# The closing rows, gates and edge sums of a four-layer graph network, done in run order in two stages

**Profiler page.** One profiled execution on the slowest core, in us unless ns is written; L12 is line 12 of the kernel. 1 busy time (PEld: TensorE's weight loads), 2 busy tenths in 40 slices (PEclk: granted clock), 3 DMA queues, 4 the chain that ended last, 5 costly groups with the idle time before them and its releaser, 6 DMA issues. The chain is left out here.

```text
span 5310.2 us, 60074 instructions
## 1 busy us (share of the span) xinstructions
PE 2481.9 (47%) x14585; PEld 2303.4 (43%) x14585; DVE 3477.5 (65%) x11669; ACT 2238.1 (42%) x5422; POOL 3097.9 (58%) x2653
## 2 busy tenths in 40 slices
PE   3775666588688764333330004765510001444364
PEld 3665656588687653223220003755510001443364
DVE  6885555577678666656656885555547883555685
ACT  3663222122478654424432324655525663444300
POOL 3555777655455128738637854888842225777377
PEclk9999777788888755555555555777865555666665
DMA  6996777688778534448865763444446884445453
GB/s 188 307 303 215 226 228 231 199 282 285 220 234 249 158 114 136 127 123 183 201 202 106 161 167 98 97 98 97 88 108 228 298 311 161 121 121 120 105 156 105
DMA packets 691272, 949.97 MB, mean 179 GB/s; under 512 B 427910, under 2 KB 457488, under 8 KB 690924
## 3 DMA queue, kind: packets, MB, share of 16 engines
q1 hardware_dynamic: 401420, 508.90, 30.3%
q0 software_dynamic: 122560, 193.74, 18.9%
q10 hardware_dynamic: 166944, 243.50, 12.5%
HBM read 514.73 MB, written 433.74 MB: 179 GB/s over the span
## 5 line engine op out<-in xcount | busy, mean ns | idle before, releaser
L1308 POOL DMA_INDIRECT gat_G<-gt,IDR x588 | 792.3, 1348 | 434.2 <-POOLq L75 204.0
L998 POOL DMA_INDIRECT a_gcn_G<-h,IDX x392 | 405.3, 1034 | 359.6 <-PE ps L1068 200.5
L2090 PE MATMUL ps<-ident,gate_R 128*96 128x128 f32 x392 | 89.9, 422 | 867.7 <-DMA gate_R<-hy,IDX 867.7
L2072 POOL DMA_INDIRECT gate_R<-hy,IDX x392 | 405.7, 1035 | 132.6 <-issue 122.0
L2090 PEld LDWEIGHTS ps<-ident,gate_R 128*96 128x96 f32 x392 | 74.9, 199 | 879.3 <-issue 575.9
L1051 ACT ACTIVATE a_gcn_DG<-ident,META 128x128 f32<-128x128 f32 x588 | 181.0, 388 | 647.1 <-DVE a_gcn_S L1029 646.7
L1066 PE MATMUL ps<-a_gcn_S,a_gcn_G 128*96 128x128 f32 x1176 | 284.0, 332 | 219.0 <-DVE a_gcn_S L1029 93.5
L1806 POOL DMA_INDIRECT res<-att_O,IDR x196 | 321.3, 1639 | 96.7 <-issue 56.4
L508 POOL DMA_INDIRECT find_S<-search,find_kc x196 | 199.5, 1018 | 225.5 <-DVE find_kc L502 173.8
L1385 PE MATMUL ps<-ident,gat_N 128*96 128x128 f32 x392 | 96.8, 424 | 481.5 <-DVE gat_N L1361 481.5
L1066 PEld LDWEIGHTS ps<-a_gcn_S,a_gcn_G 128*96 128x96 f32 x1176 | 208.7, 210 | 223.4 <-issue 120.3
(11 more groups left out here) (430 smaller groups left out, 9114.1 us busy)
## 6 DMA issues: line engine op xcount, KB each, us to landing
hx<-r_h_XH ACTq DMA_DIRECT2D x56, 672.0 KB, 4.5
h<-r_h_O ACTq DMA_DIRECT2D x112, 336.0 KB, 4.3
a_gcn_DR<-in_dst_lin SPq DMA_DIRECT2D x84, 448.0 KB, 7.3
hy<-r_out_HY ACTq DMA_DIRECT2D x56, 672.0 KB, 3.0
nr<-gat_N SPq DMA_DIRECT2D x84, 364.0 KB, 4.3
res<-zero_zero SPq DMA_DIRECT2D x85, 350.0 KB
gt<-r_gt_O ACTq DMA_DIRECT2D x56, 364.0 KB
gt<-gat_O SPq DMA_DIRECT2D x56, 364.0 KB, 2.9
```

Source lines behind the costliest of these rows:

```text
L998: po.indirect_dma_start(out=G[:, k, c, :], out_offset=None, in_=table, in_offset=bass.IndirectOffsetOnAxis(ap=rows_of[:, n * C + c:n * C + ...
L1308: po.indirect_dma_start(out=G[:, b, c, :], out_offset=None, in_=table, in_offset=bass.IndirectOffsetOnAxis(ap=index[:, n * C + c:n * C + c ...
L2072: po.indirect_dma_start(out=R[:, k, s * C + c, :], out_offset=None, in_=d["hy"], in_offset=bass.IndirectOffsetOnAxis(ap=g["IDX"][:, column ...
```

**Starting point.**

| what | value |
|---|---|
| median of 3 runs | 5316.47 us (5306.24 to 5323.17) |
| the profiled execution's own time | 5311.92 us |
| its span in the profile | 5310.2 us |
| VectorE busy | 3477.5 us (65%) |
| GpSimd busy | 3097.9 us (58%) |
| TensorE busy | 2481.9 us (47%) |
| ScalarE busy | 2238.1 us (42%) |
| DMA | 949.97 MB, mean 179 GB/s |

**Computes.**

```python
exp_s = exp(clip(einsum('ehd,ehd->eh', q, k), -10, 10))        # third layer, by edge
norms = segment_sum(exp_s, rows, nvar)[rows]
res = segment_sum((exp_s / (norms + 1e-08))[:, :, None] * v, rows, nvar).reshape(nvar, d)
x = x + (h + res)
h = maximum(layernorm(x), 0.0)
# fourth layer, also by edge
concat = concatenate([h[src], h[dst], edge_attr], axis=-1)     # 96 + 96 + 64
gated = sigmoid(concat @ W_e + b_e) * softplus(concat @ W_n + b_n)
h_new = segment_sum(gated, dst, n)
x = x + (h + h_new / clip(segment_sum(ones, dst, n), 1.0, None)[:, None])
```

**Patch.** The four closing passes become two stages in which edges are always in run order. The first, `tail_rows` beside `node_rows`, goes over the 28 edge chunks from the last to the first and over the nodes in double chunks. Node rows are normalised and go straight to the output, with two of their operations on GpSimd. Tail rows are normalised, their `x + h` is stored as `base`, and a backward scan along each partition spreads a tail's `h` over all edges of its run; this is turned and stored as columns `hdt`. In its first 21 turns GpSimd also gathers the source rows of `res` for 21 edge chunks into SBUF. The second stage, `gates`, normalises the source row of each edge from these, multiplies, forms the gates by logarithms and exponentials, sums over a run by a scan along the partition (a factor that is zero at a run's start), multiplies with reciprocal counts that the preparation now computes, adds `base`, and scatters to the output by tail; the sources of the last 7 chunks are gathered in its first 7 turns. A short chain at the end carries sums across partitions and adds them to the output. The tables `hy` and `msg3` are gone.

```diff
-        run(g, rows(g, "out_edges"))
-        run(g, rows(g, "out"))
-        run(g, gates(g))
-        run(g, aggregate(g, "edge"))
+        with nc.sbuf_tensor("RG", [P, RING * C, D + HEADS], F32) as RG:
+            g["RG"] = RG
+            run(g, tail_rows(g), node_rows(g))
+            run(g, gates(g))
...
+            v.reciprocal(g["RC"][:], Y[:, :, 0])
+            v.drain()
+            v.scalar_tensor_tensor(out=fm[:], in0=g["RC"][:], scalar=1.0, in1=g["FTM"][:], op0=ALU.mult, op1=ALU.mult,
+                                   accum_out=g["RCF"][:])
...
+RING = 21
+def node_rows(g):
...
+    def scaled(po, n):
+        k = n % 2
+        po.wait_ge(st["rb"], n + 1)
+        po.wait_ge(st["y"], max(n - 1, 0))
+        po.tensor_tensor(X[:, k].rearrange("p c (h e) -> p c h e", h=HEADS),
+                         R[:, k, :, 0:D].rearrange("p c (h e) -> p c h e", h=HEADS),
+                         over(rb[:, k].unsqueeze(3), [P, C2, HEADS, HC]), ALU.mult).then_inc(st["mu"], 1)
+    def stats(v, n):
+        k = n % 2
+        v.wait_ge(st["mu"], n + 1)
+        v.wait_ge(st["h"], max(n - 1, 0))
+        v.tensor_tensor(X[:, k], X[:, k], A[:, k], ALU.add)
+        v.drain()
+        norm_stats(v, st, X[:, k], small[:, k], S6)
...
+    def sum_y(po, n):
+        k = n % 2
+        po.wait_ge(st["h"], n + 1)
+        po.tensor_tensor(H[:, k], H[:, k], X[:, k], ALU.add).then_inc(st["y"], 1)
+    def store(sp, n):
+        sp.wait_ge(st["y"], n + 1)
+        sp.dma_start(rows_of(out, n, 0), H[:, n % 2]).then_inc(sto[n % 2], 16)
...
+    w.on("sync", (load, 0), (store, 4), after=end_sp)
+    w.on("vector", (stats, 2), (shares, 1), (shift, 2))
+    w.on("scalar", (root, 2), (apply, 2))
+    w.on("gpsimd", (sum_y, 3), (scaled, 1))
...
+def tail_rows(g):
...
+    def gather(po, n):
+        b = n % 4
+        if n >= RING:
+            return
+        if n >= 4:
+            po.wait_ge(got[b], base[f"g{b}"] + 16 * C * (n // 4))
+        for c in range(C):
+            po.indirect_dma_start(out=RG[:, n * C + c, :], out_offset=None, in_=d["res"],
+                                  in_offset=bass.IndirectOffsetOnAxis(ap=g["IDR"][:, R_SRCROW, n * C + c:n * C + c + 1], axis=0),
+                                  bounds_check=g["last_of"][RES], oob_is_err=False).then_inc(got[b], 16)
...
+    def stats(v, m):
+        k, b = m % 2, m % 3
+        v.wait_ge(ld[b], 32 * (m // 3 + 1))
+        v.wait_ge(st["ba"], max(m - 2, 0))
+        v.tensor_scalar(rb[:], R[:, b, :, D:WM], 1.0e-8, None, ALU.add)
+        v.drain()
+        v.reciprocal(rb[:], rb[:])
+        v.drain()
+        v.tensor_tensor(X[:, b].rearrange("p c (h e) -> p c h e", h=HEADS),
+                        R[:, b, :, 0:D].rearrange("p c (h e) -> p c h e", h=HEADS),
+                        over(rb[:].unsqueeze(3), [P, C, HEADS, HC]), ALU.mult)
+        v.drain()
+        v.tensor_tensor(X[:, b], X[:, b], A[:, b], ALU.add)
+        v.drain()
+        norm_stats(v, st, X[:, b], small[:, k], S6)
...
+    def apply(act, m):
+        n, k, b = chunk_of(m), m % 2, m % 3
+        act.wait_ge(st["nb"], m + 1)
+        act.wait_ge(st["sp"], max(m - 1, 0))
+        act.wait_ge(st["ba"], max(m - 1, 0))
+        act.activation(FN[:, k, :, 0:C - 1], over(F["same_next"][:, n * C:n * C + C - 1].unsqueeze(1), [P, D, C - 1]), ACT.Copy)
+        for c in range(C):
+            last = act.activation(HD[:, k, :, c], X[:, b, c, :], ACT.Relu, bias=MK[:, k, 1, c:c + 1],
+                                  scale=MK[:, k, 0, c:c + 1])
+        last.then_inc(st["h"], 1)
+    def tail_sum(po, m):
+        k, b = m % 2, m % 3
+        po.wait_ge(st["h"], m + 1)
+        po.wait_ge(sb_[k], 16 * (m // 2))
+        po.tensor_tensor(BA[:, k], X[:, b], HD[:, k].rearrange("p e c -> p c e"), ALU.add).then_inc(st["ba"], 1)
+    def spread(v, m):
+        n, k = chunk_of(m), m % 2
+        v.wait_ge(st["ba"], m + 1)
+        v.scalar_tensor_tensor(out=HD[:, k, :, C - 1], in0=SPR[:, 1 - k, :, 0], scalar=F["same_next"][:, n * C + C - 1:n * C + C],
+                               in1=HD[:, k, :, C - 1], op0=ALU.mult, op1=ALU.add)
+        v.drain()
+        v.wait_ge(st["tr"], max(2 * m - 2, 0))
+        v.tensor_tensor_scan(SPR[:, k].rearrange("p e c -> p (e c)")[:, ::-1], FN[:, k].rearrange("p e c -> p (e c)")[:, ::-1],
+                             HD[:, k].rearrange("p e c -> p (e c)")[:, ::-1], 0.0, ALU.mult, ALU.add).then_inc(st["sp"], 1)
...
+    def store(sp, m):
+        n, k = chunk_of(m), m % 2
+        sp.wait_ge(st["ba"], m + 1)
+        sp.dma_start(run_rows(d["base"], n), BA[:, k]).then_inc(sb_[k], 16)
+        sp.wait_ge(st["ht"], 2 * m + 2)
+        sp.dma_start(d["hdt"][:, n * CR:(n + 1) * CR], HT[:, k]).then_inc(sh[k], 16)
...
+    w.on("gpsimd", (tail_sum, 2), (gather, 0), before=begin_po, after=end_po)
+    w.on("vector", (stats, 1), (spread, 2), (shift, 1), before=begin_v)
+    w.on("scalar", (turned, 3), (root, 1), (apply, 1), before=begin_act)
+    w.on("tensor", (turn, 2))
...
 def gates(g):
...
+        sp.wait_ge(st["xs"], max(n - 2, 0))
+        sp.dma_start(YS[:, n % 3], run_rows(d["ys"], n)).then_inc(ld[n % 3], 16)
...
+    def load_base(sp, n):
+        sp.wait_ge(st["ob"], max(n - 2, 0))
+        sp.dma_start(BA[:, n % 3], run_rows(d["base"], n)).then_inc(lb[n % 3], 16)
...
+    def gather(po, n):
+        j = n + RING
+        if j >= ECH:
+            return
+        po.wait_ge(st["xs"], n + 1)
+        for c in range(C):
+            po.indirect_dma_start(out=RG[:, n * C + c, :], out_offset=None, in_=d["res"],
+                                  in_offset=bass.IndirectOffsetOnAxis(ap=IDR[:, R_SRCROW, j * C + c:j * C + c + 1], axis=0),
+                                  bounds_check=g["last_of"][RES], oob_is_err=False).then_inc(got[j % 4], 16)
...
+    def stats(v, n):
+        k, slot = n % 2, n % RING
+        if n >= RING:
+            v.wait_ge(got[n % 4], ready(n))
+        v.wait_ge(ld[n % 3], 16 * (n // 3 + 1))
+        v.wait_ge(st["h"], max(n - 1, 0))
+        rows_ = RG[:, slot * C:(slot + 1) * C, :]
+        v.tensor_scalar(rb[:], rows_[:, :, D:WM], 1.0e-8, None, ALU.add)
+        v.drain()
+        v.reciprocal(rb[:], rb[:])
+        v.drain()
+        v.tensor_tensor(X[:, k].rearrange("p c (h e) -> p c h e", h=HEADS),
+                        rows_[:, :, 0:D].rearrange("p c (h e) -> p c h e", h=HEADS),
+                        over(rb[:].unsqueeze(3), [P, C, HEADS, HC]), ALU.mult)
+        v.drain()
+        v.tensor_tensor(X[:, k], X[:, k], YS[:, n % 3], ALU.add).then_inc(st["xs"], 1)
+        v.drain()
+        norm_stats(v, st, X[:, k], small[:, k], S6)
+    def root(act, n):
+        k = n % 2
+        act.wait_ge(st["var"], n + 1)
+        act.activation(small[:, k, 3, :], small[:, k, 1, :], ACT.Ln, bias=g["eps_col"][:], scale=1.0 / D)
+        act.drain()
+    def inverse(act, n):
+        k = n % 2
+        act.activation(small[:, k, 2, :], small[:, k, 3, :], ACT.Exp, scale=-0.5).then_inc(st["root"], 1)
+    def shift(v, n):
+        k = n % 2
+        v.wait_ge(st["root"], n + 1)
+        v.tensor_tensor(small[:, k, 4, :], small[:, k, 0, :], small[:, k, 2, :], ALU.mult).then_inc(st["nb"], 1)
+    def apply(act, n):
+        k = n % 2
+        act.wait_ge(st["nb"], n + 1)
+        act.wait_ge(st["tr"], max(2 * n - 2, 0))
+        for c in range(C):
+            last = act.activation(H[:, k, c, :], X[:, k, c, :], ACT.Relu, bias=small[:, k, 4, c:c + 1],
+                                  scale=small[:, k, 2, c:c + 1])
...
+    def add_bias(v, n):
+        v.wait_ge(st["mm"], n + 1)
+        v.wait_ge(st["ab"], max(n - 1, 0))
+        v.tensor_tensor(ZB[:, n % 2], z, over(bias[:].unsqueeze(1), [P, C, 2 * D]), ALU.add).then_inc(st["zb"], 1)
...
+        act.wait_ge(st["zb"], n + 1)
+        act.activation(AB[:], ZB[:, k], ACT.Abs)
+        act.drain()
+        act.activation(TT[:, k], AB[:], ACT.Exp, scale=-1.0).then_inc(st["ab"], 1)
+    def logs(act, n):
+        k = n % 2
+        act.wait_ge(st["ab"], n + 1)
+        act.wait_ge(st["u"], max(n - 1, 0))
+        act.activation(LG[:, k], TT[:, k], ACT.Ln, bias=1.0).then_inc(st["lg"], 1)
+    def exponents(v, n):
+        k = n % 2
+        v.wait_ge(st["lg"], n + 1)
+        v.wait_ge(st["sg"], max(n - 1, 0))
+        v.scalar_tensor_tensor(out=SP[:, k], in0=ZB[:, k, :, D:2 * D], scalar=0.0, in1=LG[:, k, :, D:2 * D],
+                               op0=ALU.max, op1=ALU.add)
+        v.scalar_tensor_tensor(out=U[:, k], in0=ZB[:, k, :, 0:D], scalar=0.0, in1=LG[:, k, :, 0:D],
+                               op0=ALU.min, op1=ALU.subtract).then_inc(st["u"], 1)
+    def sigmoids(act, n):
+        k = n % 2
+        act.wait_ge(st["u"], n + 1)
+        act.wait_ge(st["ms"], max(n - 1, 0))
+        act.activation(SG[:, k], U[:, k], ACT.Exp).then_inc(st["sg"], 1)
...
+    def sums(v, n):
+        v.wait_ge(st["sg"], n + 1)
```

(211 more changed lines are left out.)

159 lines of the change are left out of this document (130 added, 29 removed).

**Estimate beforehand.** VectorE at the row passes' busy share was taken to set both stages' pace, GpSimd close to it in gathering turns. 515 plus 480 gave 995 us for 1380, less perhaps 15 of preparation: 370 gained, 4945 us, between 4860 and 5050.

**Effect.** Change in run time: -4.9%.

| | before | after |
|---|---|---|
| median | 5315.23 us | 5054.49 us (5033.88 to 5070.33, 4 runs) |
| ratio to before | | 0.9508, 95% interval 0.9468 to 0.9547 |
| the profiled execution's own time | 5311.92 us | 5048.76 us |
| VectorE busy | 3477.5 us | 3382.1 us |
| GpSimd busy | 3097.9 us | 3076.5 us |

The account below looks back on a forecast made before the run.

Parts of the forecast that it names:

- the forecast said 480: Second stage: 12.8 us of VectorE a chunk, 15 us at the share; 28 chunks 420 us, with filling and closing chain about 480.
- 515 us forecast: First stage: 28 turns take about 490 us, with filling and draining 515.
- at the same busy share 17 us: First stage, VectorE a turn: 14.5 us of work becomes 17 us at the row passes' 42.6 of 50 us.
- 17.6 us for GpSimd: First stage, the 21 gathering turns: five chunk-wide sums and products of 1.6 us plus seven gathers at 1.37 us.
- 14.5 forecast: First stage, VectorE a turn: three times 4.7 us, less two scalings of 0.86, plus 1.56 scan and about 0.5 small operations.
- moved two of VectorE's scalings to GpSimd: First stage: two scalings of 0.86 us each were subtracted from VectorE's work of a turn.
- The additional preparation: Before the closing stages: perhaps 15 us more, the forecaster's own estimate, taken off the gain.
- wins nothing: First stage: at 515 us it was to gain nothing over the two row passes' 505 us, although `hy` is no longer written.
- The strongest way to a slower kernel: Engines' turns add up: first stage 35 us a turn, 970 us; second 29 us, 830 us; kernel about 5740 us; slower 0.02.

**Why the direction was right and the size wrong.**

**The gain is real and comes from where it was forecast.** The pass that fetched two rows an edge (556 us, 392 gathers by GpSimd, one every 1.37 us) and the pass that read the messages back and summed them (329 us) became one stage of 497 us; the forecast said 480. It does not gather for most of its chunks, and its edge sums are a scan of 1.56 us a chunk on VectorE. With sources gathered only 7 chunks ahead instead of 21, so that 98 of the 196 gathers went back into this stage, it took 612 us, at 22.8 us a chunk in the turns that gather, with GpSimd idle for about 0.3 us at a time, instead of 15.1 us; the first stage took 665 us instead of 634, and the kernel 5203.8 us. So the main cause of the faster kernel is that GpSimd's gathers left the stage that they bound, half of them for good and most of the rest to a stage that carries them for nothing. The run shows this for the 98 gathers that were moved back, 114 of the 388 us gained in the two passes; that the other half of the gathers and the separate summing pass (329 us) are gone is read from the traces alone, and no run put either back.

**The step that failed is the first stage: 515 us forecast, 634 measured, and this is the whole miss and more.** The forecast took VectorE's work of a turn at the busy share of the old pass (43 of 50 us), "at the same busy share 17 us", and 17.6 us for GpSimd where it gathers. A turn took 21.3 us, or over 23 us once its gathers were done. The work itself was not underrated: VectorE was busy 16.5 us a turn, 4.1 us of it held up, for 14.5 forecast. What failed is that waiting between the engines and the transfers was put at the old pass's share, and holding one another up at nothing. Two things were left out.

The first is the stores. Two loops run through the landing of a store into a tile of two buffers: VectorE's node statistics release the load that stands ahead of the stores in SyncE's order, the stores leave with the turn's loads in one burst and land 8 to 9 us later, and the work that they release leads back to the next statistics. One loop is the tail rows' `base`, the other the node rows' output. With the buffer of `base` alone four deep instead of two the stage took 666 us, with that of the output alone 637 us, with both 580 us. Opening one of two equal loops gains nothing; opening the first even cost 32 us, since GpSimd's sum then fell beside a small VectorE product in the other loop, which took 2.93 us (median) instead of 0.17.

The second is that VectorE stands still beside GpSimd's sums and products. The forecast moved two of VectorE's scalings to GpSimd as if that cost VectorE nothing. In the changed kernel such hold-ups add 4.1 us to a turn, for the 1.7 us that were taken off it: an addition of 672 columns takes 2.70 us instead of 0.86 us, a scaling 1.24 instead of 0.86, and three operations on 7 or 14 columns 0.68 to 0.89 us instead of 0.16. Of these, most lay in time in which VectorE would have waited for the stores: with GpSimd's sum of the node rows nearly left out the stage fell from 634 to 613 us only. With both buffers deep the same cut brought it from 580 to 495 us, part of which may be GpSimd's own 3 us in the turns that gather; but the turns without gathers, in which GpSimd had time to spare, fell as well, from 19.3 to 16.5 us. The two causes hide each other: one is worth 54 us, the other 21 us, both together 139 us. The forecast's 515 us was reached only with both out of the way.

That VectorE is held by GpSimd is also what the Trainium skill states, "SBUF — State Buffer", Who interferes with whom: a VectorE instruction with two inputs in SBUF contends with a GpSimd instruction that reads SBUF, one in a mode that uses both ports contends with GpSimd too, and the one that is issued later blocks until the other has ended; a VectorE instruction with at most one input there, outside those modes, does not contend. The trace agrees: small operations of two inputs, and a TENSOR_SCALAR of 14 columns that took 3.6 us for 0.17 us, end within 0.1 us of GpSimd's, and the statistics of 96 columns with one input take 0.24 us with and without a GpSimd sum beside them. In which mode the TENSOR_SCALAR ran no trace here shows. It goes the other way too: in six of the changed kernel's turns without gathers GpSimd's sum took 4.2 to 4.3 us instead of 3.02 where a VectorE scan of two inputs had begun just before it (4370.81 against 4370.88), with the scan at its 1.56 us; in the next of these turns the sum began first (4488.57 against 4488.74), and the scan took 4.26 us and the sum 3.01. There the one that began first went first, as the page has it. Elsewhere the records are mixed: some held VectorE operations are recorded as beginning half a microsecond before GpSimd's, against the page, others 0.1 to 1.7 us after; GpSimd's recorded starts are rough.

**The smaller terms.** The second stage was 17 us above the forecast (497 for 480). The additional preparation was taken as 15 us, an estimate that no row gave, and shows as 0.6 us (the search tables' transfer starts 0.6 us later). The closing part began 15 us earlier in the profiled run, for no reason in the change, so the profile's gain of 263 us is 248 us of the two stages and these 15. The forecast of the stage that "wins nothing" was right in kind: it does not win, it loses 139 us.

**The strongest way to a slower kernel** was that the engines' turns add up, to 35 us in the first stage and 29 us in the second. In the second they overlapped, as forecast; in the first a weaker form came true, 21 to 24 us a turn, through stores and through VectorE's hold-ups.

**What to carry to other kernels.**

Before scaling busy times, follow each buffer of a new stage around once: who must have let go of it, through which queue, and what stands ahead of that transfer in the queue's order; here a store that lands 8 to 9 us behind a late load made engines wait in every turn with two buffers, and not with four. Look at the DMA's share inside a turn and not only at its mean: 50% here was 93% in the burst and 12% after it. When two loops have the same length, opening one shows nothing, so test them together. Work that is moved to GpSimd is not free for VectorE: count what VectorE's operations lose beside it, and count it again after every other wait has been removed, since it hides in them.

**What the runs showed of the hardware.**

- A VectorE operation can be held until a GpSimd operation has ended, however small it is: 7 columns took 3.69 us and 14 columns 3.61 us beside a GpSimd sum of 3.02 us, 0.17 us otherwise. By the records these two had begun 0.5 to 0.6 us before GpSimd's and ended with it. Statistics of 96 columns with one input were not held (0.24 us beside such a sum and without).
- The same pair holds either way: a GpSimd sum that began 0.07 us after a VectorE scan took 4.30 us and the scan 1.56; where the sum began 0.17 us ahead, it took 3.01 us and the scan 4.26 (changed kernel, turns without gathers).
- Taking work off GpSimd made a stage longer. With sources gathered 7 chunks ahead, so that 14 of its 21 gathering turns were gone, the first stage took 665 us instead of 634: without gathers ahead of it GpSimd's node sum falls on a product of 7 columns inside the loop (2.67 us for 0.17 us, the median of its 28 turns, most of which are 23 to 24 us long), where it had stood beside work that had time.
- Stores of 336 KB landed after 3.0 and 3.5 us (median; `base` and the node rows' output) in the kernel before, and `base` after 8.9 us in the first stage, where 3.4 MB of loads and stores leave within 4 us: in that burst the DMA engines are busy 93% of the time at 308 GB/s, over the whole stage 50%. That the burst is the reason is not shown: no run spread the transfers out.
